# A sandwich layer on 8 cores: how the first three routed chunks get their combination weights

## The chip, the cores and the metric

The kernel runs on all 8 cores of one Trainium2 chip. Each core computes one sequence of the batch of 8; no core talks to another, but they share the memory. The metric is the device time in microseconds of the slowest core. Cores 0 to 3 are one die, 4 to 7 the other.

## The reference

For each sequence of 512 tokens and 256 channels:

```
x = x + layernorm(mamba2_block(layernorm(x)))      # scan over 4 tiles of 128 tokens
x = x + layernorm(moe(layernorm(x)))

# moe(h), h: [512, 256]
probs = softmax(h @ router_w.T)                    # 16 experts
top 4 of them, scaled to sum 1  -> comb [512, 16]  # zero for the experts not chosen
y[e]   = (silu(h @ w_gate[e]) * (h @ w_up[e])) @ w_down[e]      # 176 columns per expert
routed = sum over e of comb[:, e] * y[e]
shared = (silu(h @ sh_gate) * (h @ sh_up)) @ sh_down            # 704 columns
moe    = routed + sigmoid(h @ sh_gate_w) * shared
```

All experts are computed for all tokens; `comb` weights them. The 16 x 176 = 2816 hidden columns of the routed experts are 22 chunks of 128, so a chunk spans one or two experts.

## The kernel before, in words

Values are kept as two float32r parts (`_hi` and `_lo`, the rounded value and what is left of it), and a product is three matmuls: high by high, high by low, low by high (`three`, lines 982 to 984, and `down`, lines 1232 to 1234).

The feed-forward half is a list of steps, `STEPS`. Steps 0 to 5 and 6 to 11 are the six shared chunks, for tokens 0 to 255 and then 256 to 511 (the last of each, 5 and 11, with 64 rows in the down product); steps 12 to 33 are the 22 routed chunks with all 512 tokens. `EARLY` is 6 and `FIRST_ROUTED` is 12.

Each engine has its order written out by hand, and semaphores join them:

- TensorE runs for each step s: `up(s)` (the gate product into `p_g`, then the up product into `p_u`, 6 matmuls each), `down_all(s - 2)` (6 matmuls of 256 columns for a shared step, 12 for a routed one), then what `after_up` has for s. There the routing is worked in: `turn_logits` at 6, `mark(0)` at 8, `turn_comb` at 10 (four transposes of `comb`, line 1256, into `p_comb`, bank 2) and `mark(1)` at 12. `mark` is a matmul with zeros that opens a bank for the output sums: `mark(1)` writes `out_cols(3)`, bank 2 too.
- ScalarE runs `silu_gate(s)` (lines 559, 561) and `hidden_high(s)` (the high part of the hidden value, line 571), and in that `high_weights`, the high part of the weights of a chunk some steps ahead (line 507), which waits for its raw load.
- VectorE runs `hidden(s)`: for a routed chunk it first multiplies the gate by `spread`, the combination weights of that chunk's rows (line 910), then by the up product (line 913). Then come a routing piece (`during`: `centre`, `best`, `softmax`, `combine`, `turn_comb` for steps 6 to 10) and `hidden_low(s)` (line 919). `gate_shared(0)` and `(1)` follow steps 11 and 12; the latter waits for `mark(1)`.
- GpSimd makes the low parts of the weights (`low_weights`, line 370), and earlier in the scan the sums of squares (`squares`, lines 377 and 382).
- SyncE is the queue of the loads. Its order from the routing on is: store `comb_t` to DRAM (line 311), wait for that, then for each routed chunk r its spread loads, one for each expert in it, and a weight load `load_raw(9 + r)` (line 298).

`spread` is [128, 512]: row p of chunk r is the row of `comb_t` of the expert to which that hidden column belongs. There is no broadcast across partitions in a plain read, so it goes through DRAM: each spread load reads a row of 2 KB again for each of its partitions. Three `spread` buffers are used in turn, so the loads of r = 0, 1, 2 wait for the store alone, and those of r wait for `weighted_done` of r - 3.

Of the kernel before, what the change touches and what calls it, by code (L numbers as in the profile page):

```python
# [7 lines left out]
SEQ, D_MODEL = 512, 256  # L8
# [6 lines left out]
P = 128  # L15
# [76 lines left out]
def sandwich_kernel(nc, x, w_in, w_out, small_d, gates_w, moe_w, ident_d, causal_d, later_d, index_d, out):  # L92
# [6 lines left out]
    def sem(name):  # L99
        if name not in sems:  # L100
            sems[name] = whole.enter_context(nc.semaphore(name))
        return sems[name]
# [8 lines left out]
    def alloc(name, shape, dt=F32):  # L111
        return whole.enter_context(nc.sbuf_tensor(name, shape, dt))
# [24 lines left out]
    with whole:  # L137
# [73 lines left out]
        hits = alloc("hits", [P, QS, EXPERTS, TOP_K])  # L211
        top8 = alloc("top8", [P, QS, 8]); idx8 = alloc("idx8", [P, QS, 8], U32); idxf = alloc("idxf", [P, QS, 8])
        comb_t = alloc("comb_t", [EXPERTS, SEQ])

        w_hi = [alloc(f"w_hi{i}", [P, W_COLS], F32R)[:] for i in range(W_SLOTS // 2)]
# [28 lines left out]
        p_g, p_u = [bank[1], bank[4]], [bank[7], bank[3]]  # L245
        p_shared = [bank[6], bank[5]]
        p_out = [bank[6], bank[0], bank[5], bank[2]]
        p_logit, p_logit_tok, p_comb = bank[2], bank[0], bank[2]

        def shared_cols(q):  # L250
            return p_shared[q // PAIR][:, (q % PAIR) * D_MODEL:(q % PAIR + 1) * D_MODEL]
# [1 line left out]
        def out_cols(q):  # L253
            return p_out[q][:, 0:D_MODEL]
# [11 lines left out]
        def expert_rows(r):  # L266

            first = r * P // I_MOE
            cut = min((first + 1) * I_MOE - r * P, P)
            parts = [(slice(0, cut), first)]  # L270
            return parts + ([(slice(cut, P), first + 1)] if cut < P else [])
# [2 lines left out]

        def spread_level(r):

            return 16 * sum(spread_parts[i] for i in range(r % SPREAD_SLOTS, r + 1, SPREAD_SLOTS))

        with nc.Block() as block:
            @block.sync  # L280
            def _(sp):
                w_in_v = w_in.rearrange("(k p) n -> p k n", p=P)
                x_v = x.rearrange("(q p) d -> p q d", p=P)

                for i in range(2):
                    sp.dma_start(x_in[:, steps_of(i), :], x_v[:, steps_of(i), :]).then_inc(sem(f"x_loaded{i}"), 16)
                for i, cols in enumerate(W_IN_PARTS):
                    sp.dma_start(win_raw[:, :, cols], w_in_v[:, :, cols]).then_inc(sem(f"win_loaded{i}"), 16)
                sp.dma_start(causal[:], causal_d).then_inc(sem("causal_loaded"), 16)
                sp.dma_start(w_o[:], w_out.rearrange("(h p) n -> p h n", p=P)).then_inc(sem("wo_loaded"), 16)  # L290
                sp.dma_start(rw_raw[:], gates_w.rearrange("(k p) e -> p k e", p=P)).then_inc(sem("rw_loaded"), 16)
                sp.dma_start(index[:], index_d).then_inc(sem("index_loaded"), 16)

                def load_raw(c):

                    if c >= RAW_SLOTS:
                        sp.wait_ge(sem("w_lo_done"), c - RAW_SLOTS + 1)
                    sp.dma_start(raw[c % RAW_SLOTS][:, w_cols(c)], moe_w[c, :, w_cols(c)]).then_inc(sem(f"raw_loaded{c % RAW_SLOTS}"), 16)

                sp.wait_ge(sem("win_lo_done"), len(W_IN_PARTS))
                for c in range(RAW_SLOTS):
                    load_raw(c)

                sp.wait_ge(sem("silu_bc_done"), 1)
                for half in range(2):
                    sp.dma_start(c_act[half * STATE:(half + 1) * STATE, :], bc_act[STATE:P, :]).then_inc(sem(f"c_copied{half}"), 16)
                for c in range(RAW_SLOTS, W_SLOTS + RAW_SLOTS):
                    load_raw(c)
                sp.wait_ge(sem("comb_t_done"), 1)  # L310
                sp.dma_start(comb_dram, comb_t[:]).then_inc(sem("comb_stored"), 16)
                sp.wait_ge(sem("comb_stored"), 16)
                for r in range(ROUTED_CHUNKS):
                    if r >= SPREAD_SLOTS:

                        sp.wait_ge(sem("weighted_done"), r - SPREAD_SLOTS + 1)
                    for rows, e in expert_rows(r):
                        sp.dma_start(spread[r % SPREAD_SLOTS][rows, :], comb_dram[e:e + 1, :].to_broadcast(
                            [rows.stop - rows.start, SEQ])).then_inc(sem(f"spread_loaded{r % SPREAD_SLOTS}"), 16)
                    if W_SLOTS + RAW_SLOTS + r < CHUNKS:  # L320
                        load_raw(W_SLOTS + RAW_SLOTS + r)
                for q in range(QS):
                    sp.wait_ge(sem(f"final_done{q}"), 1)
                    sp.dma_start(out[tokens(q), :], final[:, q, :]).then_inc(sem("out_stored"), 16)
                sp.wait_ge(sem("out_stored"), 16 * QS)

            @block.gpsimd
            def _(pool):
# [34 lines left out]
                def skip(q):  # L363

                    pool.wait_ge(sem("silu_x_done"), HEADS)
                    nc.gpsimd.tensor_tensor(xd[:, q], conv[:, 0:HEADS, tokens(q)], over(d_row, P), ALU.mult).then_inc(sem("xd_done"), 1)

                def low_weights(c):
                    pool.wait_ge(sem("w_hi_done"), c + 1)
                    nc.gpsimd.tensor_tensor(w_lo[slot_of(c)][:, w_cols(c)], raw[c % RAW_SLOTS][:, w_cols(c)], f32(w_hi[slot_of(c)][:, w_cols(c)]), ALU.subtract).then_inc(sem("w_lo_done"), 1)  # L370

                def squares(q):

                    pool.wait_ge(sem("ysq_done"), q + 1)
                    if q:
                        pool.wait_ge(sem("sq_sum_done"), q)
                    nc.gpsimd.tensor_tensor(sq_pair[:], ysq[q % 2][:, 0:2, :], ysq[q % 2][:, 2:4, :], ALU.add).then_inc(sem("sq_pair_done"), 1)
                    pool.wait_ge(sem("sq_pair_done"), q + 1)
                    if q >= 2:

                        pool.wait_ge(sem("sq_filled"), q - 1)
                    nc.gpsimd.tensor_tensor(sq_sum[q % 2][:], sq_pair[:, 0, :], sq_pair[:, 1, :], ALU.add).then_inc(sem("sq_sum_done"), 1)
# [16 lines left out]
                nc.gpsimd.tensor_tensor(w_o[:], w_o[:], over(norm_col, D_MODEL), ALU.mult).then_inc(sem("w_o_done"), 1)  # L399
                skip(2)  # L400
                skip(3)
                squares(0)
                squares(1)
                power_1(0)
# [20 lines left out]
            def _(act):  # L425
# [153 lines left out]
                def route_exps():  # L579

                    act.wait_ge(sem("centred_done"), 1)
                    nc.scalar.activation(exp_above[:], centred[:], ACT.Silu, bias=-1.0)
                    nc.scalar.activation(exp_below[:], centred[:], ACT.Silu, bias=1.0, scale=-1.0)
                    nc.scalar.activation(sg_tanh[:].unsqueeze(2), logits[:, :, SHARED_GATE:SHARED_GATE + 1], ACT.Tanh, scale=0.5).then_inc(sem("exps_done"), 1)

                high_weights(3)
                silu_gate(0)
                squares(2)
# [9 lines left out]
                for s in range(EARLY, len(STEPS)):  # L599
                    silu_gate(s)  # L600
                    if s == EARLY + 1:
                        route_exps()
                    hidden_high(s)

                for q in range(QS):
                    act.wait_ge(sem("shiftf_done"), q // PAIR + 1)
# [3 lines left out]
            def _(dve):  # L610
# [276 lines left out]
                    nc.vector.tensor_tensor(comb[:], picked[:], wide(rkept[:]), ALU.mult).then_inc(sem("comb_done"), 1)  # L887

                def turn_comb():
                    dve.wait_ge(sem("comb_turned"), 1)  # L890
                    nc.vector.tensor_copy(comb_t[:], p_comb[0:EXPERTS, :]).then_inc(sem("comb_t_done"), 1)

                def gate_shared(i):
# [9 lines left out]
                def hidden(s):  # L903
                    c, half = STEPS[s]
                    b, cols, rows = s % 2, columns(half), rows_of(s)
                    dve.wait_ge(sem("silu_g_done"), s + 1)
                    if c >= SHARED_CHUNKS:
                        r = c - SHARED_CHUNKS
                        dve.wait_ge(sem(f"spread_loaded{r % SPREAD_SLOTS}"), spread_level(r))
                        nc.vector.tensor_tensor(weighted[b][:], p_g[b][:], spread[r % SPREAD_SLOTS][:], ALU.mult).then_inc(sem("weighted_done"), 1)  # L910
                        dve.wait_ge(sem("weighted_done"), r + 1)
                    dve.wait_ge(sem("u_filled"), ups(s))
                    nc.vector.tensor_tensor(hidden_bank(s)[rows, cols], weighted[b][rows, cols], hidden_bank(s)[rows, cols], ALU.mult).then_inc(sem("hidden_done"), 1)  # L913
# [65 lines left out]
            def _(pe):  # L979
# [279 lines left out]
                def mark(i):  # L1259

                    if i == 0:
                        pe.wait_ge(sem("centred_done"), 1)
                    else:
                        pe.wait_ge(sem("comb_t_done"), 1)
                    nc.tensor.matmul(out_cols(i * PAIR + 1), rows_r[0][:], xt_hi[:, 0, 0:D_MODEL], start=True, stop=True).then_inc(sem("bank_marked"), 1)

                def rest_of_scan():
                    scan_carried(QS - 1)
# [2 lines left out]
                    for q in range(PAIR, QS):  # L1271
                        sum_squares(q)

                after_up = {0: rest_of_scan, EARLY: turn_logits, EARLY + 2: lambda: mark(0), EARLY + 4: turn_comb, FIRST_ROUTED: lambda: mark(1)}

                def down_all(s):
                    half = STEPS[s][1]
# [63 lines left out]
```

## Time and profile before

| | |
|---|---|
| median of 3 runs | 198.16 us (198.08 to 198.51) |
| profiled execution, slowest core (2) | span 195.5 us |
| spans of the eight cores | 188.8 to 195.5 us |
| TensorE matmuls busy | 175.7 us, 90% |
| VectorE, ScalarE, GpSimd busy | 116.2, 87.0, 82.9 us |
| chain that ended last | TensorE 77%, VectorE 9%, DMA 7%, issue 2% |
| of it the spread loads, the store of `comb_t` | 4%, 1% |

The profiled execution is known by its span, the time from the first to the last instruction of a core; the times of the runs hold some 2.7 us more. The granted clock is TensorE's, as a share of its full speed: 1.00 is 2.4 GHz and 0.50 is 1.2 GHz. The busy shares are means over a scan, in which TensorE often waits, and a feed-forward half, in which it hardly does.

### The profile page before, as it was taken

To read this page: it belongs to the slowest core of one execution; us is meant where nothing else is said; L and a number is where in the kernel's file an instruction comes from. 1 tells how busy PE (TensorE), PEld (TensorE's weight loads), DVE (VectorE), ACT (ScalarE), POOL (GpSimd) and SP (SyncE) were. 2 spreads that over 40 slices of the span, in tenths; PEclk is the share of its full clock that TensorE was granted. 3 is DMA by queue.
4 is the path that set the end of the run, shared out by engine and by line. 5 is a ranking of instruction groups with operands and counts; after the bars stand their busy time and mean duration, and the time that the engine had idled before them with its cause. 6 is when DMAs were issued, how large, how long until landed. Compare 5 with 4: busy or idle time off the path is not lost.

```text
span 195.5 us, 2845 instructions; the slowest of 8 cores (188.8 to 195.5 us)
## 1 busy us (share of the span) xinstructions
PE 175.7 (90%) x1012; PEld 149.9 (77%) x1012; DVE 116.2 (59%) x245; ACT 87.0 (44%) x153; POOL 82.9 (42%) x73
## 2 busy tenths in 40 slices
PE   5499999996599699999779999999999999999970
PEld 4276778894489598998558888888888888888860
DVE  2667896789945874885085455454445545445553
ACT  3233969671361434455046533454443455442221
POOL 2563599555425810028034553334554333551011
PEclk9958999999669999999957999999999999999998
DMA  4844220002400430002986847999667469620003
GB/s 124 231 152 131 113 54 0 2 0 80 134 5 2 119 122 3 0 2 53 167 223 168 250 114 144 130 148 204 177 143 147 155 144 121 156 78 16 0 0 107
DMA packets 11359, 20.14 MB, mean 103 GB/s; under 512 B 1856, under 2 KB 4544, under 8 KB 11344
## 3 DMA queue, kind: packets, MB, share of 16 engines
q1 hardware_dynamic: 10912, 19.80, 42.7%
q10 hardware_dynamic: 432, 0.15, 0.4%
q8 instruction: 8, 0.13, 0.3%
q14 instruction: 7, 0.06, 0.1%
HBM read 19.12 MB, written 0.56 MB: 101 GB/s over the span
## 4 chain that ended last, share of the span: by engine, by line
PE 77%; DVE 9%; DMA 7%; issue 2%; POOL 1%; POOLq 0%; DVEq 0%; ACT 0%; SPq 0%
PE bank L982 16%; PE bank L983 15%; PE bank L984 15%; PE bank L1232 6%; PE bank L1233 6%; PE bank L1234 6%; PE bank L1145 4%; DMA spread<-comb_scratch 4%; DVE x L777 3%; DMA x_in<-in_x 3%; PE bank L1100 2%; PE bank L1085 1%; DMA comb_scratch<-comb_t 1%; DVE xn L801 1%; PE bank L1080 1%
## 5 line engine op out<-in xcount | busy, mean ns | idle before, releaser
L370 POOL TENSOR_TENSOR w_lo<-win_raw,w_hi 128x768 fp32r<-128x768 f32 x15 | 27.6, 1842 | 37.6 <-ACT w_hi L507 37.5
L571 ACT ACTIVATE seg_hi<-bank 128x512 fp32r<-128x512 f32 (+2 forms) x34 | 17.8, 523 | 53.6 <-DVE bank L913 53.6
L370 POOL TENSOR_TENSOR win_lo<-win_raw,win_hi 128x768 fp32r<-128x768 f32 (+1 forms) x13 | 23.6, 1817 | 27.6 <-ACT win_hi L507 27.6
L910 DVE TENSOR_TENSOR weighted<-bank,spread 128x512 f32<-128x512 f32 x22 | 15.2, 691 | 31.8 <-ACT bank L561 25.3
L982 PE MATMUL bank<-xt_hi,win_hi 128*128 128x512 f32 (+2 forms) x82 | 31.3, 382 | 1.9 <-DVE seg_lo L919 1.9
L983 PE MATMUL bank<-xt_lo,win_hi 128*128 128x512 f32 (+2 forms) x82 | 30.6, 373 | 0.0
L984 PE MATMUL bank<-xt_hi,win_lo 128*128 128x512 f32 (+2 forms) x82 | 30.4, 371 | 0.0
L919 DVE TENSOR_TENSOR seg_lo<-bank,seg_hi 128x512 fp32r<-128x512 f32 (+2 forms) x34 | 20.3, 596 | 17.0 <-ACT seg_hi L571 16.9
L982 PE MATMUL bank<-xt_hi,w_hi 128*128 128x512 f32 (+1 forms) x72 | 27.7, 385 | 2.7 <-DVE bank L913 2.7
L984 PE MATMUL bank<-xt_hi,w_lo 128*128 128x512 f32 (+1 forms) x72 | 27.2, 377 | 0.0
L983 PE MATMUL bank<-xt_lo,w_hi 128*128 128x512 f32 (+1 forms) x72 | 27.2, 377 | 0.0
L913 DVE TENSOR_TENSOR bank<-weighted,bank 128x512 f32<-128x512 f32 (+2 forms) x34 | 20.4, 601 | 8.4 <-PE bank L984 7.2
L982 PEld LDWEIGHTS bank<-xt_hi,win_hi 128*128 128x128 f32 (+1 forms) x82 | 15.9, 194 | 5.2 <-DVE seg_lo L919 2.1
L561 ACT ACTIVATE bank<-bank 128x512 f32<-128x512 f32 x22 | 12.8, 583 | 14.4 <-PE bank L984 14.4
L982 PEld LDWEIGHTS bank<-xt_hi,w_hi 128*128 128x128 f32 x72 | 14.7, 204 | 4.8 <-issue 2.9
L984 PEld LDWEIGHTS bank<-xt_hi,win_lo 128*128 128x128 f32 (+1 forms) x82 | 15.8, 193 | 3.2 <-issue 0.6
L983 PEld LDWEIGHTS bank<-xt_lo,win_hi 128*128 128x128 f32 (+1 forms) x82 | 15.9, 193 | 2.3 <-issue 0.3
L1232 PE MATMUL bank<-w_hi,seg_hi 128*128 128x256 f32 x60 | 17.1, 284 | 0.0
L1233 PE MATMUL bank<-w_lo,seg_hi 128*128 128x256 f32 x60 | 17.0, 284 | 0.0
L1234 PE MATMUL bank<-w_hi,seg_lo 128*128 128x256 f32 x60 | 16.9, 282 | 0.0
L984 PEld LDWEIGHTS bank<-xt_hi,w_lo 128*128 128x128 f32 x72 | 14.6, 203 | 2.3
L983 PEld LDWEIGHTS bank<-xt_lo,w_hi 128*128 128x128 f32 x72 | 14.8, 205 | 1.8
(169 smaller groups left out, 340.7 us busy)
## 6 DMA issues: line engine op xcount, KB each, us to landing
win_raw<-in_moe SPq DMA_DIRECT2D x27, 384.0 KB, 3.8
spread<-comb_scratch SPq DMA_DIRECT2D x8, 256.0 KB, 6.1
spread<-comb_scratch SPq DMA_DIRECT2D x4, 224.0 KB, 4.3
spread<-comb_scratch SPq DMA_DIRECT2D x4, 192.0 KB, 6.5
spread<-comb_scratch SPq DMA_DIRECT2D x4, 160.0 KB, 5.4
x_in<-in_x SPq DMA_DIRECT2D x2, 256.0 KB, 4.0
win_raw<-in_W_in SPq DMA_DIRECT2D x2, 256.0 KB, 6.8
win_raw<-in_W_in SPq DMA_DIRECT2D x1, 512.0 KB, 8.4
```

Of the source, the lines that this page charges most:

```text
L370: nc.gpsimd.tensor_tensor(w_lo[slot_of(c)][:, w_cols(c)], raw[c % RAW_SLOTS][:, w_cols(c)], f32(w_hi[slot_of(c)][:, w_cols(c)]), ALU.subtr ...
L561: nc.scalar.activation(p_g[b][:], p_g[b][:], ACT.Silu).then_inc(sem("silu_g_done"), 1)
L571: nc.scalar.activation(h_hi[s % H_SLOTS][rows, cols], hidden_bank(s)[rows, cols], ACT.Copy).then_inc(sem("h_hi_done"), 1)
L910: nc.vector.tensor_tensor(weighted[b][:], p_g[b][:], spread[r % SPREAD_SLOTS][:], ALU.mult).then_inc(sem("weighted_done"), 1)
L913: nc.vector.tensor_tensor(hidden_bank(s)[rows, cols], weighted[b][rows, cols], hidden_bank(s)[rows, cols], ALU.mult).then_inc(sem("hidden_ ...
L919: nc.vector.tensor_tensor(h_lo[s % H_SLOTS][rows, cols], hidden_bank(s)[rows, cols], f32(h_hi[s % H_SLOTS][rows, cols]), ALU.subtract).the ...
L982: nc.tensor.matmul(dst, lh, rh, start=start, stop=False)
L983: nc.tensor.matmul(dst, lh, rl, start=False, stop=False)
L984: return nc.tensor.matmul(dst, ll, rh, start=False, stop=stop)
L1232: nc.tensor.matmul(dst, hh[:, tokens(q)], hi, start=(s == (0, EARLY)[q // PAIR] and q % PAIR == 0), stop=False, skip_group_check=True)
L1233: nc.tensor.matmul(dst, hh[:, tokens(q)], lo, start=False, stop=False, skip_group_check=True)
L1234: last = nc.tensor.matmul(dst, hl[:, tokens(q)], hi, start=False, stop=(s in (EARLY - 1, FIRST_ROUTED - 1, len(STEPS) - 1)), skip_group_ch ...
```

## The change

The routed chunks r = 0, 1, 2 no longer load `spread` from DRAM. GpSimd builds a selection matrix `picks[:, r, :]` of 16 x 128 for each from the identity: column p has its one in the row of the expert of hidden column p. TensorE multiplies `picks` with the turned weights in two parts, `comb_hi` and `comb_lo`, into bank 2, and ScalarE copies the product to `spread[r]`. Chunks from r = 3 on load as before, and the store to DRAM stays. `mark(1)` moves from step 12 to 13, behind the third product, and waits for its copy.

```
@@ buffers
+        comb_hi = alloc("comb_hi", [EXPERTS, SEQ], F32R)
+        comb_lo = alloc("comb_lo", [EXPERTS, SEQ], F32R)
+        picks = alloc("picks", [EXPERTS, SPREAD_SLOTS, P], F32R)
-        p_logit, p_logit_tok, p_comb = bank[2], bank[0], bank[2]
+        p_logit, p_logit_tok, p_comb, p_spread = bank[2], bank[0], bank[2], bank[2]
@@ SyncE
                     if r >= SPREAD_SLOTS:
                         sp.wait_ge(sem("weighted_done"), r - SPREAD_SLOTS + 1)
-                    for rows, e in expert_rows(r):
-                        sp.dma_start(spread[r % SPREAD_SLOTS][rows, :], comb_dram[e:e + 1, :]...)
+                        for rows, e in expert_rows(r):
+                            sp.dma_start(spread[r % SPREAD_SLOTS][rows, :], comb_dram[e:e + 1, :]...)
                     if W_SLOTS + RAW_SLOTS + r < CHUNKS:
                         load_raw(W_SLOTS + RAW_SLOTS + r)
@@ GpSimd: between skip(3) and squares(0)
+                def pick_rows():
+                    pool.wait_ge(sem("ident_loaded"), 16)
+                    for r in range(SPREAD_SLOTS):
+                        for rows, e in expert_rows(r):
+                            last = nc.gpsimd.tensor_copy(picks[:, r, rows], ident[0:EXPERTS, e:e + 1].to_broadcast([EXPERTS, rows.stop - rows.start]))
+                    last.then_inc(sem("picks_done"), 1)
@@ ScalarE
+                def high_comb():
+                    act.wait_ge(sem("comb_turned"), 1)
+                    nc.scalar.activation(comb_hi[:], p_comb[0:EXPERTS, :], ACT.Copy).then_inc(sem("comb_hi_done"), 1)
+                def copy_spread(r):
+                    act.wait_ge(sem("spread_filled"), r + 1)
+                    nc.scalar.activation(spread[r][:], p_spread[:], ACT.Copy).then_inc(sem("spread_copied"), 1)
                     silu_gate(s)
                     if s == EARLY + 1:
                         route_exps()
+                    if s in (FIRST_ROUTED, FIRST_ROUTED + 1):
+                        copy_spread(s - FIRST_ROUTED + 1)
                     hidden_high(s)
+                    if s == EARLY + 4:
+                        high_comb()
+                    if s == EARLY + 5:
+                        copy_spread(0)
@@ VectorE
                 def turn_comb():
-                    dve.wait_ge(sem("comb_turned"), 1)
+                    dve.wait_ge(sem("comb_hi_done"), 1)
+                    nc.vector.tensor_tensor(comb_lo[:], p_comb[0:EXPERTS, :], f32(comb_hi[:]), ALU.subtract).then_inc(sem("comb_lo_done"), 1)
                     nc.vector.tensor_copy(comb_t[:], p_comb[0:EXPERTS, :]).then_inc(sem("comb_t_done"), 1)
@@ VectorE, hidden(s)
-                        dve.wait_ge(sem(f"spread_loaded{r % SPREAD_SLOTS}"), spread_level(r))
+                        if r < SPREAD_SLOTS:
+                            dve.wait_ge(sem("spread_copied"), r + 1)
+                        else:
+                            dve.wait_ge(sem(f"spread_loaded{r % SPREAD_SLOTS}"), spread_level(r))
@@ TensorE, mark(1)
-                        pe.wait_ge(sem("comb_t_done"), 1)
+                        pe.wait_ge(sem("spread_copied"), SPREAD_SLOTS)
+                def spread_comb(r):
+                    if r == 0:
+                        pe.wait_ge(sem("picks_done"), 1)
+                        pe.wait_ge(sem("comb_lo_done"), 1)
+                        pe.wait_ge(sem("comb_t_done"), 1)
+                    else:
+                        pe.wait_ge(sem("spread_copied"), r)
+                    nc.tensor.matmul(p_spread[:], picks[:, r, :], comb_hi[:], start=True, stop=False)
+                    nc.tensor.matmul(p_spread[:], picks[:, r, :], comb_lo[:], start=False, stop=True).then_inc(sem("spread_filled"), 1)
+                def last_spread():
+                    spread_comb(2)
+                    mark(1)
-                after_up = {0: rest_of_scan, EARLY: turn_logits, EARLY + 2: lambda: mark(0), EARLY + 4: turn_comb, FIRST_ROUTED: lambda: mark(1)}
+                after_up = {0: rest_of_scan, EARLY: turn_logits, EARLY + 2: lambda: mark(0), EARLY + 4: turn_comb,
+                            FIRST_ROUTED - 1: lambda: spread_comb(0), FIRST_ROUTED: lambda: spread_comb(1), FIRST_ROUTED + 1: last_spread}
```

## Rows read from the trace of the kernel before

**Rows 1.** The chain that ended last, core 2: start us, us, what

```profile
87.73 0.69 DVE comb_t L891
88.43 2.01 DMA comb_scratch<-comb_t
90.46 7.01 DMA spread<-comb_scratch
...
98.30 0.71 DVE bank L913
```

**Rows 2.** Timeline of TensorE, core 2: start us, us, instruction [idle before it <-releaser]

```profile
87.09 0.60 PE L1256 MATMUL bank<-ident,comb 128*16 128x128 f32 x4
...
88.82 0.28 PE L1234 MATMUL bank<-win_hi,seg_lo 128*128 128x256 f32 x1
...
95.14 0.40 PE L984 MATMUL bank<-xt_hi,w_lo 128*128 128x512 f32 x1
95.47 0.38 PE L1232 MATMUL bank<-win_hi,seg_hi 64*128 64x256 f32 x1
95.69 0.28 PE L1233 MATMUL bank<-win_lo,seg_hi 64*128 64x256 f32 x1
...
99.14 0.77 PE L982 MATMUL bank<-xt_hi,w_hi 128*128 128x512 f32 x1 [2.70 <-DVE bank L913]
...
106.04 0.39 PE L982 MATMUL bank<-xt_hi,win_hi 128*128 128x512 f32 x1
```

**Rows 3.** Stretches, core 2: length, busy us of each engine, granted clock, DMA share, GB/s

```profile
98.00:104.00 6.00, 4.86 (x12) 3.83 (x13) 4.41 (x8) 3.34 (x6) 1.94 (x2) 0.50 0.79 200
```

**Rows 4.** Timeline of TensorE, core 5

```profile
68.42 0.39 PE L982 MATMUL bank<-xt_hi,win_hi 128*128 128x256 f32 x1 [1.83 <-DVE seg_lo L919]
...
98.47 0.47 PE L982 MATMUL bank<-xt_hi,w_hi 128*128 128x512 f32 x1 [0.57 <-DVE bank L913]
...
102.77 0.40 PE L982 MATMUL bank<-xt_hi,win_hi 128*128 128x512 f32 x1
...
185.74 0.28 PE L1234 MATMUL bank<-win_hi,seg_lo 128*128 128x256 f32 x1
```

**Rows 5.** The view of the cores

```profile
core 5: 191.7 us, clock 0.949
```

**Rows 6.** Timeline of ScalarE, core 2

```profile
75.64 0.59 ACT L577 ACTIVATE logit_rows<-bank 18x512 f32<-18x512 f32 x1
...
87.54 0.84 ACT L507 ACTIVATE w_hi<-win_raw 128x768 fp32r<-128x768 f32 x1
...
99.52 0.84 ACT L507 ACTIVATE win_hi<-win_raw 128x768 fp32r<-128x768 f32 x1
100.25 0.60 ACT L561 ACTIVATE bank<-bank 128x512 f32<-128x512 f32 x1
```

**Rows 7.** Timelines of VectorE, core 3 (first row) and core 5

```profile
87.95 0.68 DVE L891 COPY comb_t<-bank 16x512 f32<-16x512 f32 x1 [0.50 <-PE bank L1256]
...
89.18 0.68 DVE L891 COPY comb_t<-bank 16x512 f32<-16x512 f32 x1 [0.50 <-PE bank L1256]
```

**Rows 8.** DMA issues, whole span, then 90 to 93 us: count, KB, median landing us

```profile
win_raw<-in_moe SPq DMA_DIRECT2D x27, 384.0 KB, 3.8
...
win_raw<-in_moe SPq DMA_DIRECT2D x2, 384.0 KB, 8.8
```

**Rows 9.** Timeline of GpSimd in the scan, core 2

```profile
37.30 0.73 POOL L377 TENSOR_TENSOR sq_pair<-ysq 128x256 f32<-128x256 f32 x1 [1.43 <-ACT ysq L514]
38.11 0.46 POOL L382 TENSOR_TENSOR sq_sum<-sq_pair 128x128 f32<-128x128 f32 x1
39.56 0.73 POOL L377 TENSOR_TENSOR sq_pair<-ysq 128x256 f32<-128x256 f32 x1 [0.99 <-ACT ysq L514]
```

**Rows 10.** Stretch 70 to 75 us, core 4 (first row) and core 5

```profile
70.00:75.00 5.00, 5.00 (x35) 4.27 (x34) 2.35 (x6) 2.21 (x6) 0.00 (x0) 0.90 0.02 3
...
70.00:75.00 5.00, 5.00 (x31) 5.00 (x31) 2.54 (x7) 1.31 (x4) 0.48 (x1) 0.67 0.17 62
```

More of the change, by code:

```diff
@@ L275, in spread_level @@
         def spread_level(r):
-            return 16 * sum(spread_parts[i] for i in range(r % SPREAD_SLOTS, r + 1, SPREAD_SLOTS))
+            return 16 * sum(spread_parts[i] for i in range(r % SPREAD_SLOTS + SPREAD_SLOTS, r + 1, SPREAD_SLOTS))
         with nc.Block() as block:
@@ L316, in _ @@
                         sp.wait_ge(sem("weighted_done"), r - SPREAD_SLOTS + 1)
-                    for rows, e in expert_rows(r):
-                        sp.dma_start(spread[r % SPREAD_SLOTS][rows, :], comb_dram[e:e + 1, :].to_broadcast(
-                            [rows.stop - rows.start, SEQ])).then_inc(sem(f"spread_loaded{r % SPREAD_SLOTS}"), 16)
+                        for rows, e in expert_rows(r):
+                            sp.dma_start(spread[r % SPREAD_SLOTS][rows, :], comb_dram[e:e + 1, :].to_broadcast(
+                                [rows.stop - rows.start, SEQ])).then_inc(sem(f"spread_loaded{r % SPREAD_SLOTS}"), 16)
                     if W_SLOTS + RAW_SLOTS + r < CHUNKS:
@@ L401, in _ @@
                 skip(3)
+                pick_rows()
                 squares(0)
@@ L1263, in mark @@
                     else:
-                        pe.wait_ge(sem("comb_t_done"), 1)
-                    nc.tensor.matmul(out_cols(i * PAIR + 1), rows_r[0][:], xt_hi[:, 0, 0:D_MODEL], start=True, stop=True).then_inc(sem("bank_marked"), 1)
+                        pe.wait_ge(sem("spread_copied"), SPREAD_SLOTS)
+                    nc.tensor.matmul(out_cols(i * PAIR + 1), rows_r[0][:], xt_hi[:, 0, 0:D_MODEL], start=True, stop=True).then_inc(sem("bank_marked"), 1)
+                def spread_comb(r):
+                    if r == 0:
+                        pe.wait_ge(sem("picks_done"), 1)
+                        pe.wait_ge(sem("comb_lo_done"), 1)
+                        pe.wait_ge(sem("comb_t_done"), 1)
+                    else:
[5 more added lines that the diff above has]
+                    mark(1)
                 def rest_of_scan():
```

## The prediction, made before the change was run

> **What bounds the kernel now.** I read the core view first, then the chain that ended last, then TensorE's timeline round the wait the chain names, then the same place on other cores.
>
> TensorE is the bound: it is 90% busy and 77% of the chain is its own, as the table above has it. The one place where the chain leaves it in the second half is where the change works. The chain goes through the copy of the turned weights `comb_t`, the store to DRAM (2.01 us), the first spread load (7.01 us) and the second multiply of `hidden` (98.30) [rows 1]. There TensorE waits 2.70 us before `up(14)` at 99.14, and the stretch behind it ran at a granted clock of 0.50, the 1.2 GHz level [rows 2, 3]. So the price on core 2 is the wait and the half clock: from `up(14)` to `up(15)` it takes 6.90 us [rows 2], where core 5 at full clock takes 4.30 [rows 4]. That is 2.70 + 2.60 = 5.3 us.
>
> It is a price of some cores only. Core 5 waits 0.57 us there and keeps its clock [rows 4]. The time is the slowest core's, so the question is not what core 2 saves, but what the new path costs each core, and which core is then last.
>
> After `up(15)` TensorE is closed up: core 5 needs 82.97 us from there to its last matmul (102.77 to 185.74) and 5.96 from that to the end of its span [rows 4, 5]. Nothing in the change touches this.
>
> **The sum, made on core 2.** The four transposes of the weights start at 87.09 and `comb_t` at 87.73 [rows 1, 2]. TensorE is fed until the last matmul of `down(9)`, issued at 88.82, so it is free at 88.94 [rows 2]. Spacing: `up` and `down` of a full step are 12 matmuls of 512 columns and 12 of 256 in 4.30 us [rows 4], which makes 0.235 and 0.118 each. Where the number of rows changes (128 to 64 at 95.47) the first matmul comes 0.09 late and the second 0.10 late: 0.33 and 0.22 instead of 0.235 and 0.118 [rows 2]. The selection matrices have 16 rows, so I charge that 0.19 going in and 0.19 coming out.
>
> - `comb_hi` on ScalarE is queued behind `high_weights`, which starts at 87.54 [rows 6]. The next instruction follows such a one after 0.73 (99.52 to 100.25 [rows 6]), so it starts at 88.27. I price it as the 18x512 copy, 0.59 [rows 6]: done 88.86.
> - VectorE now waits for that instead of the transposes, then does `comb_lo` and `comb_t`, two of 0.69 [rows 1] that overlap by some 0.1: 88.89 to 90.17. Behind it stand `hidden_low(10)` and `hidden(11)`; they move by about 1.8 us, to 90.5 and 90.9. `up(12)` needs the first only for its second half, at about 92.4, so that costs nothing.
> - `spread_comb(0)` stands ahead of `up(12)` on TensorE and waits for `comb_t`. From a VectorE end to a matmul is 0.13 (98.30 + 0.71 to 99.14 [rows 1, 2]): start 90.31. A **new wait of 1.37 us**.
> - Its two matmuls: 0.47, plus 0.10 (the first delay is in the wait) and 0.19 out: 0.76. `up(12)` and `down(10)`, 12 of 512 and 6 of 256: 3.53. TensorE is at 94.60.
> - `copy_spread(0)` stands on ScalarE behind two copies of step 11 and is done by 92.5, so `spread_comb(1)` doesn't wait: 0.47 + 0.38 = 0.85, to 95.45. `up(13)` and the 64-row `down(11)`: 2.82 + 0.90, to 99.17. `spread_comb(2)`: 0.19 + 0.47, to 99.83.
> - `mark(1)` now waits for the third copy, because it writes the same bank. The product lands some 0.16 after its issue, the copy takes 0.58 to 0.60 (as the 128x512 one at 100.25 [rows 6]), then 0.13 to TensorE: **a second new wait of 0.89**, to 100.72. `mark(1)` and the late second matmul: 0.22. `up(14)` starts at 100.94.
>
> So `up(14)` begins 13.21 us after the time at which `comb_t` began before (87.73), on every core, whatever the DMAs do. Before it was 11.41 on core 2 and 9.29 on core 5 (89.18 to 98.47 [rows 4, 7]). The new path is longer on both. What it gives is the clock: core 2 is at `up(15)` at 105.2 instead of 106.04. Core 5 loses 3.9 us.
>
> **What hides elsewhere.** Weighting isn't late again: `hidden(12)` runs at about 93.3 to 94.7, before TensorE needs it at 100.9. `gate_shared(1)` moves behind `mark(1)` and holds `hidden(13)` to 103.4, while `up(15)` needs it at 105.2; that cover of 1.8 us is real but thin. ScalarE's copies before `hidden_high` lie in its idle time. On SyncE five spread loads go; the DRAM store stays ahead of `load_raw(9)`, which is issued at about 92.3 rather than 90.9. With the median landing of 3.8 us [rows 8] it is there at 96.1, when ScalarE reaches it at 96.4.
>
> GpSimd's `pick_rows` is not in the trace. Nearest are its additions, 0.46 for 128 columns against 0.73 for 256 [rows 9]: 2.1 ns a column and 0.19 fixed, so five copies with 384 columns are about 1.8 us, at most 5 x 0.46 = 2.3. It stands ahead of `squares(0)`, before which GpSimd idles 1.43, and `squares(1)` follows after 0.99 of idle [rows 9]. 2.42 us are free, so I take nothing; from there on the excess would go into the first `power_1` and the residual.
>
> **Which core is last.** With T the time of the old `comb_t`, the span is T + 13.21 + 4.30 + 82.97 + 5.96 = T + 106.44. Core 3 has T = 87.95, and I get 194.4; core 2 194.2. Core 5 has T = 89.18 [rows 7], hence 195.6, as much as the slowest of 195.5 now. Core 5 is late because its clock fell after the 1.83 us wait at 68.42: 0.67 over 70 to 75, about 3.3 us at half speed, 1.65 lost; core 4 shows 0.90 [rows 4, 10]. The wait is there on all cores, the fall on two of eight, and it seems to be chance. In an execution where no late core draws it the last T is near 87.95; where one of the latest draws it, near 89.6. I take the middle, T = 88.8: span 195.2. Before, a late T was absorbed (core 5 had the short wait), now it isn't.
>
> The profiled execution has a span of 195.5 and the median of the runs is 198.16, 2.66 more for what lies outside the span. 195.2 + 2.7 = **197.9 us**, no change that can be told (0.2%, 0.4 us, is about what can be told).
>
> The Trainium skill (TensorE: Matmul & The Clock Gate, Step-by-step: what each phase is for) says that weight loads are pulled ahead of running matmuls if row groups don't conflict or they go to the background buffer. Taken so, a change to 16 rows would cost nothing. The trace shows 0.19 per change at 95.47, and the sum goes by it; without it the sum would be 0.9 us smaller.
>
> **Rivals.**
> 1. *No late core's clock falls at 68 (chance 0.32).* T = 87.95 to 88.2: span 194.4 to 194.7, time **197.1 to 197.4**. For it: six of eight cores kept 1.00. Against it: one fall among six late cores is enough.
> 2. *The hand-offs are cheaper (0.09).* Row changes on TensorE cost nothing with weights loaded ahead during the waits: four changes of 0.19 and the halves of the waits, 0.9 less, **197.0**. The rows against it are the 0.33 and 0.22 spacings. The rule quoted above is this rival.
> 3. *The clock falls at the new waits (0.12).* Place: behind `mark(1)` or `spread_comb(0)`. Price: up to 2.6 us as on core 2, 1.65 as on core 5: **199.5 to 200.5** on a late core. It decides from the first fall on a core with T over 87.3. Against: the new waits of 1.37 and 0.89 are shorter than the 1.83 after which two of eight fell.
> 4. *`load_raw(9)` is late (0.10).* It stands before `silu_gate(13)` and `copy_spread(2)` on ScalarE. If it takes over 6 us from 92.3, the copy is late and `mark(1)` with it, 1:1. At 7 to 8 us it costs 0.7 to 1.7: **198.6 to 199.6**. For it: of the two raw loads issued from 90 to 93 the median landing was 8.8 us [rows 8]. Against it: that was beside the spread loads, the first of which took 7.01 [rows 1], and the five of them are gone.
>
> The forecast itself has 0.37, with a range of its own of 197.6 to 198.5. Over all cases 196.8 to 199.4. Faster by over 0.2%: rivals 1 and 2, 0.41; within: 0.37; slower: rivals 3 and 4, 0.22.
>
> **What would show it.** Right: no wait for a spread load before the fourth routed chunk; TensorE waits near 1.4 us for `comb_t` and 0.9 for the third copy; no row of 0.50 behind 99; `up(14)` 13.2 us after the old place of `comb_t` (13.85 after the first transpose); spans of the cores closer together, those that were fast (188.8 to 192) longer by 2 to 4 us. Wrong: a new wait on ScalarE for a raw load, the clock lower after 90, or GpSimd's sums late at 41.

## The result: slower by 1.0%

| | before | changed |
|---|---|---|
| median | 198.12 us | 200.36 us |
| ratio of the runs, 95% interval | | 1.0103 [1.0053, 1.0153] |
| profiled execution, slowest core | span 195.5 | span 199.0 (core 6) |
| spans of the cores | 188.8 to 195.5 | 194.6 to 199.0 |

The profiled execution itself took 200.77 us. One of the four executions of the changed kernel took 212.97 us, with two cores of one die at a mean clock of 0.82 and 0.83; the medians count such executions and the ratios leave them out, and without it the median is 199.94 us.

The view of the cores of the changed kernel, four of eight (before: [rows 5]):

```profile
core 2: 198.6 us, clock 0.950
core 3: 195.0 us, clock 0.967
core 4: 194.6 us, clock 0.967
...
core 6: 199.0 us, clock 0.933
```

The chain that ended last, core 6, in place of [rows 1] (start us, us, what):

```profile
89.97 0.58 ACT comb_hi L601
...
91.18 0.68 DVE comb_t L919
91.99 0.46 PE bank L1306
...
103.17 0.61 ACT spread L606
103.82 0.38 PE bank L1296
```

The store and the spread load are gone from it. In their place stand the hand-offs ScalarE to VectorE to TensorE before the first product (line 1306), and TensorE to ScalarE to TensorE before `mark(1)` (line 1296).

TensorE's timeline, core 6, against [rows 2] (line 1287 turns the weights, 1306 and 1307 are the two matmuls of a product, 1013 belongs to `up`):

```profile
88.78 0.60 PE L1287 MATMUL bank<-ident,comb 128*16 128x128 f32 x4
...
91.99 0.46 PE L1306 MATMUL bank<-comb_hi,picks 16*128 16x512 f32 x1 [1.20 <-DVE comb_t L919]
92.30 0.39 PE L1307 MATMUL bank<-comb_lo,picks 16*128 16x512 f32 x1
92.62 0.51 PE L1013 MATMUL bank<-xt_hi,w_hi 128*128 128x512 f32 x1
...
95.56 0.63 PE L1013 MATMUL bank<-xt_hi,w_hi 128*128 128x512 f32 x1
...
103.82 0.38 PE L1296 MATMUL bank<-xt_hi,rows_r 128*128 128x256 f32 x1 [0.69 <-ACT spread L606]
104.04 0.54 PE L1013 MATMUL bank<-xt_hi,w_hi 128*128 128x512 f32 x1
105.23 0.63 PE L1013 MATMUL bank<-xt_hi,w_hi 128*128 128x512 f32 x1
...
109.81 0.39 PE L1013 MATMUL bank<-xt_hi,win_hi 128*128 128x512 f32 x1
```

Two waits, 1.20 and 0.69 us, and behind each of them matmuls of 0.63 us among those of 0.39. Stretches of the same core (the column of the granted clock is the third from the end, as in [rows 3]) say the same:

```profile
92.00:96.00 4.00, 4.00 (x13) 2.93 (x14) 2.62 (x6) 2.38 (x4) 1.83 (x1) 0.74 0.22 45
...
104.00:108.00 4.00, 4.00 (x12) 3.17 (x13) 2.86 (x5) 1.42 (x3) 0.01 (x1) 0.57 0.29 101
```

Core 3, one of the four (1, 3, 4, 7) on which the clock fell behind `mark(1)` alone:

```profile
86.20 0.60 PE L1287 MATMUL bank<-ident,comb 128*16 128x128 f32 x4
...
89.41 0.46 PE L1306 MATMUL bank<-comb_hi,picks 16*128 16x512 f32 x1 [1.20 <-DVE comb_t L919]
...
99.71 0.39 PE L1296 MATMUL bank<-xt_hi,rows_r 128*128 128x256 f32 x1 [0.69 <-ACT spread L606]
99.93 0.52 PE L1013 MATMUL bank<-xt_hi,w_hi 128*128 128x512 f32 x1
...
105.70 0.39 PE L1013 MATMUL bank<-xt_hi,win_hi 128*128 128x512 f32 x1
```

Core 0 had the same two waits, and its clock fell behind the first only. Its `up(14)` and `up(15)`, and the stretch:

```profile
102.95 0.39 PE L1296 MATMUL bank<-xt_hi,rows_r 128*128 128x256 f32 x1 [0.69 <-ACT spread L606]
103.17 0.40 PE L1013 MATMUL bank<-xt_hi,w_hi 128*128 128x512 f32 x1
...
107.43 0.40 PE L1013 MATMUL bank<-xt_hi,win_hi 128*128 128x512 f32 x1
```

```profile
104.00:108.00 4.00, 4.00 (x25) 3.50 (x24) 2.77 (x5) 1.82 (x3) 0.87 (x1) 1.00 0.18 59
```

From the first transpose to `up(14)` it takes 13.73 us on core 3, where the prediction had 13.85; from `up(14)` to `up(15)` 5.77, where it had 4.30 and core 0 has 4.26. On core 6 the two are 15.26 and 5.77. So the order of work ran as laid out, and the clock did not: it fell behind `mark(1)` on seven of the eight cores (all but core 0), some 1.5 us each, and behind the first wait on four (0, 2, 5 and 6), 1.5 us more. In the kernel before it fell at `up(14)` on three cores (2, 3 and 6).

### The profile page after: what moved, and what is told of

Same layout as the page of the kernel before. It is cut to its first block, busy times and chain, and to the rows that moved or that the text cites. A ratio compares the mean times of both kernels' runs of the same rounds, so it can differ in the third digit from the quotient of the medians.

```text
span 199.0 us, 2864 instructions; the slowest of 8 cores (194.6 to 199.0 us)
## 1 busy us (share of the span) xinstructions
PE 178.7 (90%) x1018; PEld 152.1 (76%) x1018; DVE 117.6 (59%) x246; ACT 89.1 (45%) x157; POOL 83.6 (42%) x78
## 4 chain that ended last, share of the span: by engine, by line
PE 76%; DVE 12%; issue 4%; DMA 3%; ACT 2%; POOL 1%; POOLq 0%; DVEq 0%; SPq 0%; ACTq 0%
PE bank L1013 16%; PE bank L1014 15%; PE bank L1015 15%; PE bank L1263 6%; PE bank L1264 6%; PE bank L1265 6%; PE bank L1176 4%; DMA x_in<-in_x 3%; DVE x L804 3%; PE bank L1131 2%; PE bank L1116 1%; DVE x_norm L654 1%; DVE xn L828 1%; PE bank L1111 1%; DVE bank L944 1%
## 5 line engine op out<-in xcount | busy, mean ns | idle before, releaser
L1015 PEld LDWEIGHTS bank<-xt_hi,win_lo 128*128 128x128 f32 (+1 forms) x82 | 16.3, 198 | 2.9
```

The lines of the kernel that those rows point to most:

```text
L1015: return nc.tensor.matmul(dst, ll, rh, start=False, stop=stop)
```

## The experiments

Two theories of the fall stood at first: A, the two new waits; B, the products with 16 rows. "Falls" below counts the cores of the profiled execution whose granted clock went under 1.00 between 86 us and the end of `down(12)`. Ratios are to the kernel before, run beside them, with a 95% interval. The first four experiments ran in one job and the last four in another, on another chip, so between the two groups the ratios are compared and not the medians.

| kernel | rows | waits us | falls behind the first product | falls at `up(14)` | median us | ratio |
|---|---|---|---|---|---|---|
| changed | 16 | 1.20, 0.69 | 4 of 8 | 7 of 8 | 200.36 | 1.0103 [1.0053, 1.0153] |
| e1_rows128 | 128 | 1.20, 0.69 | 0 | 0 | 196.83 | 0.9976 [0.994, 1.0013] |
| e2_order | 16 | none | 0 | 0 | 195.77 | 0.9966 [0.9923, 1.0009] |
| e3_both | 128 | none | 0 | 0 | 195.02 | 0.9889 [0.9818, 0.996] |
| e4_late_mark | 16 | 1.20 | 3 | 0 | 198.02 | 1.0039 [1.0006, 1.0072] |
| e5_rows64 | 64 | 1.20, 0.69 | 0 | 0 | 197.27 | 0.9963 [0.9937, 0.9989] |
| e6_six16 | 16, first product six times | none | 4 | 0 | 201.38 | 1.0185 [1.0141, 1.0229] |
| e7_six128 | 128, first product six times | none | 0 | 0 | 198.04 | 1.0004 [0.9978, 1.0029] |
| e8_both_again | 128 | none, 0.31 on one core | 0 | 0 | 195.29 | 0.9871 [0.9841, 0.9901] |

The falls are counted in one profiled execution of each kernel. The other executions bear the counts out: the granted clock, as a mean over all cores of the executions that the ratios use, is 0.949 for the changed kernel and 0.950 for e6_six16, 0.957 for e4_late_mark, and 0.961 to 0.965 for the six runs that show no fall here.

**e1_rows128.**

```
-picks = alloc("picks", [EXPERTS, SPREAD_SLOTS, P], F32R)    # comb_hi, comb_lo: [EXPERTS, SEQ]
+picks = alloc("picks", [P, SPREAD_SLOTS, P], F32R)          # comb_hi, comb_lo: [P, SEQ], set to zero at the start
-nc.gpsimd.tensor_copy(picks[:, r, rows], ident[0:EXPERTS, e:e + 1]...)
+nc.gpsimd.tensor_copy(picks[:, r, rows], ident[:, e:e + 1]...)
```

> Edit: the changed kernel, but the selection matrices and both parts of the weights have 128 rows, of which rows 16 to 127 are zero, so the six products use all rows; the order and the waits stay (1.20 us ahead of the first product, 0.69 us ahead of mark(1)). Theory A, the clock falls because of the two waits: it falls on all cores behind mark(1) and on some behind the first wait, as in the changed kernel, and the time is that of the changed kernel less 0.6 us for the row changes, some 199.7 us. Theory B, the products with 16 rows count for little with the clock: the granted clock stays at 1.00 behind mark(1) on most cores, up(14) to up(15) takes 4.3 us and not 5.77, and the time is 197 to 198 us.

TensorE's timeline and a stretch, core 6:

```profile
91.17 0.47 PE L1309 MATMUL bank<-comb_hi,picks 128*128 128x512 f32 x1 [1.20 <-DVE comb_t L922]
...
100.89 0.39 PE L1299 MATMUL bank<-xt_hi,rows_r 128*128 128x256 f32 x1 [0.69 <-ACT spread L609]
```

```profile
92.00:96.00 4.00, 4.00 (x22) 3.36 (x21) 2.70 (x5) 2.29 (x5) 1.85 (x1) 1.00 0.57 142
...
104.00:108.00 4.00, 4.00 (x25) 3.50 (x24) 2.48 (x4) 2.51 (x5) 1.84 (x1) 1.00 0.35 61
```

The waits are the same to the hundredth and the clock stays: theory A alone is out. The time, 196.83 us, lies just under the 197 to 198 that theory B gave. From the transposes to `mark(1)` it takes 12.93 us against 13.51 on core 3 above, so the changes of row count that e1 takes away were worth 0.58. Measured against the kernel before this is no difference, as the prediction had it for a clock that keeps up.

**e2_order and e3_both.** The products and `mark(1)` move to where nothing is waited for, with 16 rows and with 128; ScalarE's copies move with them, which the cut leaves out:

```
-FIRST_ROUTED - 1: lambda: spread_comb(0), FIRST_ROUTED: lambda: spread_comb(1), FIRST_ROUTED + 1: last_spread
+FIRST_ROUTED: lambda: spread_comb(1), FIRST_ROUTED + 1: lambda: mark(1)
+before_down = {FIRST_ROUTED: lambda: spread_comb(0), FIRST_ROUTED + 1: lambda: spread_comb(2)}   # between up(s) and down_all(s - 2)
```

> Edit: the changed kernel with its 16-row products moved to where nothing is waited for: the first behind up(12), the second behind down(10), the third behind up(13) ahead of down(11), mark(1) behind down(11). Same products, waits near nothing. Theory A (the waits): the clock stays at 1.00 from 88 us on, up(14) starts 11.9 us after the first transpose of the weights in place of 13.7, the time is 195 to 196.5 us. Theory B (16 rows): the clock still falls once on most cores, up(14) to up(15) takes 5.8 us, the time is 197 to 198.5 us.

> Edit: both of the two before, products of 128 rows and no waits. Both theories expect the clock to stay; up(14) 11.3 us after the first transpose, 194.5 to 196 us. If the clock falls here too, neither the waits nor the rows are the cause.

No core fell in either. With e2 theory B alone is out too: the same six matmuls of 16 rows, apart from a wait, leave the clock up. e2's ratio includes no change, though its median lies 0.8% under that of the kernel before in that job (197.42). The time is in the range of theory A, 195 to 196.5 us, and `up(14)` starts 12.05 us after the first transpose where 11.9 was expected.

**e4_late_mark.**

```
+                    if s == FIRST_ROUTED + 2:      # in up(s), between gate and up product
+                        mark(1)
-                def last_spread(): spread_comb(2); mark(1)
-FIRST_ROUTED + 1: last_spread
+FIRST_ROUTED + 1: lambda: spread_comb(2)
```

> Edit: the changed kernel with mark(1) alone moved into up(14), between its gate and its up product, so that the wait of 0.69 us goes while the first wait (1.20 us) and the 16-row products stay. Theory A: the clock no longer falls at up(14) (8 of 8 cores in the changed kernel); 4 of 8 or so still fall behind the first wait; time 198 to 199 us. Theory B: the third 16-row product behind the 64-row product of down(11) is enough and most cores still fall; time 199 to 200 us.

Taking the 0.69 us wait away takes away the seven falls at `up(14)` (the expectations of this run and of e5 speak of 8 of 8, but core 0 had kept its clock); three cores, 0, 5 and 6, still fall behind the first wait. Core 5:

```profile
92.00:96.00 4.00, 4.00 (x13) 2.96 (x14) 2.59 (x6) 2.31 (x4) 1.83 (x1) 0.76 0.05 12
...
104.00:108.00 4.00, 4.00 (x26) 3.51 (x25) 2.33 (x5) 0.79 (x2) 0.00 (x0) 1.00 0.24 94
```

So in this place it takes both, a wait and products of few rows. The theory formed from this, B': a product of 16 rows does to the clock much what a wait does, and the two add up when they are close. If so, enough 16-row matmuls without any wait must do it.

**e6_six16 and its control e7_six128.** Both have the order of e2; the first product is computed six times, 12 matmuls in a row:

```
+for again in range(5 if r == 0 else 0):
+    nc.tensor.matmul(p_spread[:], picks[:, r, :], comb_hi[:], start=True, stop=False)
+    nc.tensor.matmul(p_spread[:], picks[:, r, :], comb_lo[:], start=False, stop=True)
```

> Edit: the order without waits, and the first 16-row product is computed six times in a row in place of once, 12 matmuls of 512 columns or 2.8 us, none of which waits. 
> Edit: the same as the run with six products, with 128 rows. Both theories expect no fall: up(12) to down(10) is 2.4 us longer than in the order without waits, the clock stays at 1.00, 197.4 us. It is the control for the run with 16 rows.

e6, core 3, timeline and stretch (TensorE has no idle time in it):

```profile
92.02 0.50 PE L1308 MATMUL bank<-comb_hi,picks 16*128 16x512 f32 x1
...
94.65 0.38 PE L1311 MATMUL bank<-comb_lo,picks 16*128 16x512 f32 x1
...
96.59 0.63 PE L1311 MATMUL bank<-comb_lo,picks 16*128 16x512 f32 x1
```

```profile
96.00:100.00 4.00, 4.00 (x10) 2.78 (x10) 1.85 (x3) 1.82 (x3) 0.86 (x1) 0.50 0.46 158
100.00:104.00 4.00, 4.00 (x15) 2.59 (x13) 0.00 (x0) 1.18 (x2) 0.96 (x1) 0.69 0.33 98
```

e7, core 3, the first of these stretches with 128 rows:

```profile
96.00:100.00 4.00, 4.00 (x21) 3.00 (x20) 1.21 (x2) 2.82 (x5) 1.83 (x1) 1.00 0.60 129
```

Both theories expected e7 to be quiet, and it was, 8 of 8. In e6 the clock fell on four of eight cores (1, 3, 4, 5) while TensorE was never idle from 92 to 104 us. The rows of the products are all that differs in TensorE's work, so B' stands. I had expected one fall of 1.5 us and, by the sum in the expectation, 199.7 us; the time was 201.38. The four cores with the fall need 17.3 to 17.4 us from the first transpose to `up(14)`, the other four 14.3, so a fall cost 3.0 us here, and the clock was back at 1.00 by `up(14)`. Why the fall is longer there is open (the waits that the expectation calls 2.6 to 3.3 us, with 3 falls of 5, were 2.44 to 3.25); the second and third products, again of 16 rows, lie inside or close behind it. e7 took 198.04 us where 197.4 was expected.

**e5_rows64.** As e1, with `picks[0:64, r, :]` and `comb_hi[0:64, :]`.

> Edit: the changed kernel, order and waits kept (1.20 and 0.69 us), with selection matrices and weights of 64 rows in place of 16 (128 gave no fall on 8 cores, 16 gave 8 of 8 at up(14) and 4 of 8 behind the first wait). If the rows of a product count in proportion, 64 rows lie between: falls on some cores, most likely at up(14), where the 64-row product of down(11) stands in front, and a time of 197 to 198.5 us. If only few rows are the matter, no core falls and the time is that of 128 rows, 196.8 us.

Core 5:

```profile
91.40 0.46 PE L1309 MATMUL bank<-comb_hi,picks 64*128 64x512 f32 x1 [1.20 <-DVE comb_t L922]
91.71 0.39 PE L1310 MATMUL bank<-comb_lo,picks 64*128 64x512 f32 x1
92.03 0.50 PE L1016 MATMUL bank<-xt_hi,w_hi 128*128 128x512 f32 x1
```

```profile
92.00:96.00 4.00, 4.00 (x20) 3.28 (x20) 2.76 (x6) 2.32 (x4) 1.84 (x1) 1.00 0.51 143
```

No core fell, so of the two expectations the second held: 64 rows are enough in this place. Its time is 197.27 us. 32 rows weren't tried. The run also settles a rival that stood beside B': that it is the change from one number of rows to another which lets the clock fall. Round the first product e5 changes rows as often as the changed kernel and its matmuls are spaced the same, 0.31, 0.32 and 0.34 us (91.40, 91.71, 92.03, then 92.37) against 0.31, 0.32 and 0.35 on core 6 above, behind the same wait; there four of eight cores fell, here none.

**e8_both_again.**

> The kernel with 128-row products and no waits once more (195.02 us, ratio 0.989 [0.982, 0.996] in four runs), with more rounds, as the version that should beat the kernel before and the changed one. Expected 194.5 to 195.5 us, ratio to before 0.985 to 0.993, no fall of the clock behind 86 us on any core; falls behind the 1.8 us wait near 68 us on none to half of the cores, as in all kernels here.

Core view, the fastest core and two of the slowest:

```profile
core 0: 188.7 us, clock 0.975
core 1: 193.3 us, clock 0.960
...
core 5: 193.8 us, clock 0.961
```

195.29 us, as expected, 1.3% under the kernel before and its interval clear of 1. This is the version that beats both, with the change's own idea: 128 rows of which 112 are zero, and each product placed where its operands are long ready.

## Why the prediction was wrong

The forecast was 197.9 us and no change; the time was 200.36. The step that failed is the one that put the clock in the path at nothing: "the new waits of 1.37 and 0.89 are shorter than the 1.83 after which two of eight fell". The runs showed falls behind these waits, on four cores behind the first and on seven behind the second, 1.5 us each; on the slowest core, 6, both, 3.0 us together. The mechanism is that of rival 3, to which I gave 0.12, with a time of 199.5 to 200.5. That the time lies in that range is partly luck: rival 3 priced one fall of 1.65 to 2.6 us, not two of 1.5, and stood on the 2.7 us that the last item below takes back.

- *The hand-offs*: held. Waits of 1.20 (the profile's idle time starts when the last matmul has ended, so 1.35 from its issue slot, 1.37 forecast) and 0.69 (0.84 likewise, 0.89 forecast); 13.73 us to `up(14)` against 13.85.
- *The row changes*: 0.58 by e1, 0.9 charged. The two are not for quite the same changes, since e1 keeps those round the 64-row `down(11)`. Rival 2, by which a change costs nothing, was not borne out: 92.30 to 92.62 is 0.32 where full-row matmuls are 0.235 apart. But the second matmul of the first product comes after 0.31 in e1 too, with 128 rows, so the 0.10 charged there is no price of the rows.
- *The clock*: failed. I measured the new waits against older waits alone and counted the 16-row products between them as full work. TensorE's busy time shows no difference between the two; e1 against the changed kernel, and e6 against e7, do. The Trainium skill (TensorE: Matmul & The Clock Gate, Part 3: Packing small matmuls) says of products with K, the number of rows, under 128 that "most of the 128×128 array sits idle". No run here measures how much of the array works, and with 64 rows no core fell; what the runs show is that the clock told 16 rows from 64 and 128.
- *Which core is last*: held in kind. Core 6 started its transposes at 88.78 after a fall near 70, as core 5 had before, and the late start was no longer absorbed by a shorter wait. With `comb_t`'s old place at 89.42 (0.64 behind the first transpose) the sum gives 195.9 for it; measured are 199.0, of which two falls are 3.0.
- *GpSimd*: held. Five copies took 1.00 us (1.8 charged) and left 0.46 of the idle time before `squares(0)`, the later idle of 1.00 unchanged:

```profile
36.56 1.00 POOL L380 CAST picks<-ident 16x128 fp32r<-16x128 f32 x5
38.02 0.72 POOL L388 TENSOR_TENSOR sq_pair<-ysq 128x256 f32<-128x256 f32 x1 [0.46 <-ACT ysq L526]
...
40.28 0.73 POOL L388 TENSOR_TENSOR sq_pair<-ysq 128x256 f32<-128x256 f32 x1 [1.00 <-ACT ysq L526]
```

- *`load_raw(9)`* (rival 4): late on two cores, and without a price. ScalarE waits for it 0.45 us on core 1 and 0.86 on core 4, one of the prediction's own signs of being wrong, but both reach `up(14)` 13.72 and 13.73 us after the first transpose, like core 3. On the other six ScalarE does not wait. ScalarE's timelines, core 4 (first row) and core 6:

```profile
96.26 0.85 ACT L519 ACTIVATE win_hi<-win_raw 128x768 fp32r<-128x768 f32 x1 [0.86 <-DMA win_raw<-in_moe]
...
99.59 0.85 ACT L519 ACTIVATE win_hi<-win_raw 128x768 fp32r<-128x768 f32 x1
```

- *The time outside the span*: mis-sized. The prediction added 2.7 us, the difference between the span of one execution (195.5) and the median of others (198.16). In all 117 executions whose time and spans are both on record the difference is 1.73 to 1.87 us, 1.77 in the profiled one of the changed kernel. So the profiled execution of the kernel before was shorter than its median one, and with 1.8 the sum would have given 197.0 us, 3.4 short of the measured time in place of 2.5.

The expected gain did come off: the waits for the spread load (2.70, 3.25 and 3.01 us on cores 2, 3 and 6) and the falls behind them (2.60, 1.54 and 2.58) are gone. It was more than paid back. From the first transpose to `up(14)` a core now needs at least 13.7 us, where core 4 before, which did not wait at all, needed 9.29 (86.27 to 95.56), and the falls come on top. From the first transpose to `up(15)` the cores before needed 13.6 to 19.2 us; now five need 19.5 and three (2, 5 and 6) 21.0 to 21.1, so every core is later than before. In e1 all need 17.4, in e3 and e8 15.6 (one 16.0).

## What to carry to other kernels

A small product that replaces a trip through DRAM is cheap in columns but not always in clock: before it is put near a wait, pad it to 64 or 128 rows with zeros, which cost no TensorE time here, and put it a step later than its operands are ready. When a wait that only some cores feel is replaced by work that all cores do, sum the change for each core, and ask which one is then last.

## What the runs showed of the hardware

- A row of TensorE at 100% busy does not say that the clock is safe: 12 matmuls of 16 rows in 2.8 us, with no idle time round them, brought a fall to 1.2 GHz on 4 of 8 cores; with 128 rows on none.
- The 1.8 to 1.9 us wait near 68 us, the same in all ten profiled executions, was followed by a fall on 23 of their 80 cores, from none of eight to five. It makes a core late by some 1.6 us (20.1 to 20.2 us from the end of the wait to the first transpose, against 18.5 to 18.6 without a fall), and it is in every version here, the fastest included.
- A fall does not always cost the same: 1.5 us in the changed kernel (5.77 against 4.26 on core 0 for the same 24 matmuls), 1.5 to 2.6 behind the long waits of the kernel before, 3.0 in e6.
